# Two value blocks ahead of the query norm, half of the second values ahead of the scores, one weight-size spread in the norm's gap, the tail's scaling on two engines

## The chip, the cores and the metric

The kernel runs on the 8 cores of one Trainium2 chip. The batch of 32 sequences is split over them, 4 sequences of 32 rows to a core, and no core waits for another. The metric is the device time of the slowest core in microseconds (us). Engines are named as in the profile: PE (TensorE, matmuls; its weight loads are PEld), DVE (VectorE), ACT (ScalarE), POOL (GpSimd) and SP (SyncE, which here only issues DMAs).

## The reference

```python
# x: (32, 32, 256), cond: (32, 256)
def adaln_attn(x, emb):                        # 16 heads of 16
    scale, shift = split(emb @ W_emb + b_emb)
    xn = rms(x) * g * (1 + scale) + shift
    q, k, v = heads(xn @ W_qkv); q, k = rms(q) * g_q, rms(k) * g_k
    o = softmax(q @ k.T / 4) @ v
    return o + o @ W_out
def attn(x):                                   # 16 heads of 16, causal
    q, k, v = heads(x @ w_qkv.T + b_qkv)
    return softmax(causal(q @ k.T / 4)) @ v @ w_out.T + b_out
def block(x, t):                               # 16 heads of 128, FFN of 1024
    shift1, scale1, gate1, shift2, scale2, gate2 = split(t @ ada_w + ada_b, 6)
    x = x + gate1 * (mha(ln(x) * (1 + scale1) + shift1) @ out_w + out_b)
    return x + gate2 * (gelu((ln(x) * (1 + scale2) + shift2) @ w1 + b1) @ w2 + b2)
def bitlinear(x, w):
    s = 127 / max(max|x| over the row, 1e-5); ws = 1 / max(mean|w|, 1e-5)
    return (clip(round(x * s), -128, 127) / s) @ (clip(round(w * ws), -1, 1) / ws).T
def ffn(x):                                    # hidden width 704
    gate, up = split(bitlinear(rmsnorm(x) * norm_weight, w_gate_up))
    return bitlinear(relu(gate)**2 * up, w_down)
x = x + attn(adaln_attn(x, cond))
x = x + ffn(block(x, cond))
```

## The kernel before

Each core holds its 128 rows as one tile of 128 partitions. Each engine has one program written out by hand, in a fixed order; semaphores join them, and an instruction that waits holds up all that stands behind it on its engine. SP issues all weight loads at the start, in one list (`loads`): 18.6 MB in the order of use. What the change touches:

- **First attention (16 small heads).** `scores(1)` puts the scores in PSUM, `sum_queries` (in the middle of `scores(1)`) the sums of squared queries. ACT turns these into the queries' inverse norm `qr` with a logarithm and an exponential (`inverse_root`, lines 655 and 657), which waits for `qsum_made`. ACT also copies the values into the block-diagonal tile `vblk`, one copy for each of the 4 sequences (`fill_values`, line 668), and makes the softmax's exponentials (`pr`, line 693). DVE subtracts the row maximum (line 842), POOL scales one half of the scores by `qr` (line 293) and DVE the other (line 848); DVE transposes the result (`pT`, line 853), and PE multiplies it with the values (`head_out`, line 417).
- **Second attention.** PE makes the values `v_ps[1]` in three matmuls: a one-row matmul that adds the bias `b_v2` (line 454), ahead of `scores(2)`, and the two halves of the contraction (line 459) behind them.
- **Big attention in 4 groups of 4 heads.** For group `g`, PE runs `project_qk(g)` (keys and queries, line 327), `attend(g-1)` (line 537), then scores (`head_scores`, line 527) and `project_v(g)` (for the last group in that order, else values first), and `project_out(g-1)` (line 548). ACT keeps the keys and values, DVE the queries (`keep_q`, line 931), the softmax (`soft_heads`) and the attended heads (`keep_a`, line 969).
- **Weight sizes.** The quantised layer needs the mean of |w| for `w_gate_up` and `w_down`. ACT sums |w| along the rows into `wsum`. `sizes_spread(j)` on PE (line 568) adds up over the partitions with a matmul against ones, and `unit(j)` on DVE (lines 984 to 987 for j = 1) makes the scale. `quantise(piece, step)` on DVE rounds the weights: pieces 0 and 1 belong to the gate and up weights and need `unit(0)`, piece 2 belongs to the down weights and needs `unit(1)`. `sizes_spread(1)` stands ahead of `project_qk(3)`, `unit(1)` ahead of piece 1.
- **Second norm and FFN.** After `project_out(3)` (line 557) PE makes the `gate2` modulation and then 6 matmuls on a zero tile (`keep_warm`, line 333), while DVE and ACT do the norm; two transposes (line 480) and the FFN (lines 597 and 615) follow.
- **Tail.** DVE adds the FFN to the residual in two halves of 128 columns and multiplies by the norm's weight into `z` (lines 1035, 1037, 1058), ACT squares for the mean and makes `std` (line 781). DVE takes max|z| over 256 columns (line 1063), makes the step (1067, 1069) and rounds; PE transposes and multiplies by the gate and up weights (8 matmuls of line 327) into the hidden row of 704 columns. DVE multiplies it together (1093 to 1098), takes max|hid| in two halves (1102), makes the scale (1105, 1107), scales and rounds two pieces of 384 and 320 columns (1112, 1115); PE transposes each (634), DVE clips each (1118), PE multiplies by the down weights (640), DVE adds the residual (1123), and two DMAs store the result. Between these steps PE runs `keep_warm(10, 7)` and `keep_warm(13, 7)`.

## Time and profile before

| | |
|---|---|
| time before, median of 3 runs | 93.61 us (93.09 to 93.72) |
| the profiled execution: its own time | 92.63 us |
| its span, slowest core (core 5) | 90.7 us |
| span of the other cores | 89.9 to 90.5 us |
| mean granted TensorE clock of the cores | 0.987 to 1.000 |
| busy: PE, DVE, ACT, POOL | 81.9, 57.2, 33.2, 16.5 us |
| DMA | 18.78 MB, nearly all before 61 us |

The 1.9 us between the profiled execution's time and its span lie around the program on the cores. The "chain that ended last" in the profile follows back from the last instruction, at each step to what released it or to the instruction ahead on its engine; its shares say which engine's work sets the end. In rows of the timeline the columns are the start in us, the length in us, engine, line, operation, tiles written and read, shape and count; square brackets give the idle time of the engine just before and what ended it. Rows of several instructions give the span of all of them. Line numbers are those of the kernel before.

### The profile page before, as it was taken

The numbers are of one execution on the slowest core, as the hardware profiler recorded it, in microseconds if no ns is written. First come the engines' busy times: TensorE is split into PE (matmuls) and PEld (weight loads), VectorE is DVE, ScalarE is ACT, GpSimd is POOL, SyncE is SP. The second block draws the span as 40 slices with busy tenths as digits, with TensorE's granted clock in tenths as the row PEclk, the third lists the DMA queues.
The fourth block names the chain that finished last, engine by engine and source line by source line (L and its number), as shares of the span: only waits on it lengthen the run. The fifth ranks groups of instructions, "written<-read, shape, count | busy, mean of one in ns | idle before, by whom it ended". The sixth has DMA issues, their size and how long they took to land.

```text
span 90.7 us, 2053 instructions; the slowest of 8 cores (89.9 to 90.7 us)
## 1 busy us (share of the span) xinstructions
PE 81.9 (90%) x807; PEld 63.5 (70%) x807; DVE 57.2 (63%) x157; ACT 33.2 (37%) x83; POOL 16.5 (18%) x43
## 2 busy tenths in 40 slices
PE   5999989889988899999999999999998999959670
PEld 1587868678856697697699769966883999525140
DVE  0675058613866743286287779998768963787970
ACT  5120558433430414359506540503007585306000
POOL 6686406802400032000000000000000740000000
PEclk9999999999999999999999999999999999999995
DMA  1989989999999999999999999930000000000002
GB/s 43 165 240 327 263 255 347 399 315 359 325 305 363 337 336 329 341 369 331 298 385 345 320 314 347 314 141 4 0 0 0 7 0 0 0 0 0 4 0 58
DMA packets 4043, 18.78 MB, mean 207 GB/s; under 512 B 577, under 2 KB 962, under 8 KB 2754
## 3 DMA queue, kind: packets, MB, share of 16 engines
q1 hardware_dynamic: 3890, 18.59, 63.3%
q8 instruction: 6, 0.10, 0.5%
q10 hardware_dynamic: 144, 0.07, 0.3%
q14 instruction: 3, 0.02, 0.1%
HBM read 18.52 MB, written 0.13 MB: 206 GB/s over the span
## 4 chain that ended last, share of the span: by engine, by line
PE 69%; DVE 17%; ACT 5%; issue 5%; DVEq 0%; POOL 0%; POOLq 0%
PE ps L327 30%; PE ps L548 6%; PE ps L333 5%; PE ps L597 4%; PE ps L615 4%; PE ps L537 3%; ACT vblk L668 3%; PE ps L502 2%; PE ps L527 2%; PE ps L417 2%; PE ps L399 2%; PE ps L557 1%; PE ps L474 1%; PE ps L355 1%; PE ps L459 1%
## 5 line engine op out<-in xcount | busy, mean ns | idle before, releaser
L327 PE MATMUL ps<-xmT,w_qkv_g 128*128 128x128 f32 x112 | 13.4, 278 | 0.0
L333 PE MATMUL ps<-warm 128*128 128x512 bf16 x41 | 12.0, 434 | 1.1 <-POOL warm L253 1.1
L327 PEld LDWEIGHTS ps<-xmT,w_qkv_g 128*128 128x128 f32 x112 | 12.8, 192 | 0.1
L333 PEld LDWEIGHTS ps<-warm 128*128 128x128 bf16 x41 | 4.3, 108 | 5.5 <-issue 1.4
L735 ACT ACTIVATE kh<-ps,pack 128x128 f32<-128x128 f32 x16 | 4.6, 368 | 9.2 <-PE ps L327 7.2
L327 PE MATMUL ps<-w_qkv_g,xmT 128*128 128x512 f32 x16 | 7.6, 599 | 0.0
L316 POOL TENSOR_TENSOR xc<-mod,rows 128x256 f32<-128x256 f32 x1 | 1.4, 1430 | 33.3 <-DVE mod L875 33.3
L327 PE MATMUL ps<-ada_w,cond_rep 128*128 128x256 f32 (+1 forms) x28 | 6.4, 357 | 0.0
L548 PE MATMUL ps<-w_out,aT 128*128 128x256 f32 x24 | 5.9, 388 | 0.0
L931 DVE TENSOR_TENSOR qh<-ps,pack 128x512 f32<-128x512 f32 x4 | 2.8, 690 | 4.3 <-PE ps L327 4.3
L548 PEld LDWEIGHTS ps<-w_out,aT 128*128 128x128 f32 x24 | 4.4, 190 | 1.0 <-issue 0.5
L960 DVE STREAM_TRANSPOSE hpT<-hpr 32x128 f32<-32x128 f32 x16 | 4.8, 303 | 0.3
L327 PEld LDWEIGHTS ps<-ada_w,cond_rep 128*128 128x128 f32 x28 | 4.6, 192 | 0.5
L742 ACT ACTIVATE vh<-ps 128x512 f32<-128x512 f32 x4 | 2.4, 597 | 5.4 <-PE ps L327 5.4
L537 PE MATMUL ps<-hpT,vh 128*128 128x128 f32 x32 | 4.2, 275 | 0.0
L327 PEld LDWEIGHTS ps<-w_qkv_g,xmT 128*128 128x128 f32 x16 | 2.7, 190 | 2.0 <-issue 1.9
L655 ACT ACTIVATE rstd<-mv,eps 128x1 f32<-128x1 f32 x2 | 0.6, 295 | 9.4 <-DVE mv L901 9.4
L537 PEld LDWEIGHTS ps<-hpT,vh 128*128 128x128 f32 x32 | 4.0, 192 | 0.1
L597 PE MATMUL ps<-xmT,w_ff 128*128 128x128 f32 x32 | 3.8, 277 | 0.2 <-DVE xmT L913 0.2
L597 PEld LDWEIGHTS ps<-xmT,w_ff 128*128 128x128 f32 x32 | 3.6, 192 | 0.4 <-issue 0.4
L615 PE MATMUL ps<-w_ff,w_qkv 128*128 128x128 f32 x32 | 3.7, 275 | 0.0
L615 PEld LDWEIGHTS ps<-w_ff,w_qkv 128*128 128x128 f32 x32 | 3.7, 192 | 0.0
(190 smaller groups left out, 156.0 us busy)
## 6 DMA issues: line engine op xcount, KB each, us to landing
w_qkv_g<-in_w_qkv SPq DMA_DIRECT2D x4, 1536.0 KB, 28.2
w_out<-in_w_out SPq DMA_DIRECT2D x2, 1024.0 KB, 33.1
w_ff<-in_w_ff SPq DMA_DIRECT2D x2, 1024.0 KB, 39.9
ada_w<-in_ada_w SPq DMA_DIRECT2D x3, 512.0 KB, 11.1
wgu<-in_w_gate_up SPq DMA_DIRECT2D x1, 1408.0 KB, 26.8
rows<-in_rows SPq DMA_DIRECT2D x1, 1152.0 KB, 14.0
wdn<-in_w_down SPq DMA_DIRECT2D x1, 768.0 KB, 34.1
w_emb<-in_w_emb SPq DMA_DIRECT2D x2, 256.0 KB, 3.6
```

What stands on the lines that cost most here:

```text
L327: last = mm(dst, w, m, start=(k == 0), stop=(k == len(pairs) - 1))
L333: mm(ps[:, b, :], warm[:, :], warm[:, :].unsqueeze(1).broadcast_to([P, 4, P]), start=True, stop=True)
L399: last = mm(sc_ps[seq, g, k * 2 * T:(k + 1) * 2 * T], qT[pair, k, seq], kT2[pair, k, b, :, :].rearrange("p r t -> p (r t)"), start=(l == 1 ...
L537: last = mm(aT_by(g, h), vh[g % 2][:, h * DH:(h + 1) * DH], hpT[:, h, :], start=True, stop=True)
L548: last = mm(y3_ps, aT[g % 2][:, h, :], w_out[:, n, :], start=(n == 0), stop=(n == H - HG - 1))
L597: return mm(hf_ps[m], w_ff1[:, k, m * P:(m + 1) * P], xmT[:, k, :], start=(k == 0), stop=(k == KD - 1))
L615: last = mm(y4_ps[c], hT[:, m, :], w_ff2[:, m, COLS[c]], start=(m == 0), stop=(m == KF - 1))
L668: f(vblk[l - 1][seq, :, b, 0:HD], heads(v_ps[l - 1][seq, :]), ACT.Copy).then_inc(sem(f"vblk_made{l}"), 1)
L735: last = f(kh[g % 2][:, h, :], kh_ps[g % 2][:, h * N:(h + 1) * N], ACT.Identity, bias=qkv_b[:, n:n + 1])
L742: f(vh[g % 2][:, :], vh_ps, ACT.Copy).then_inc(sem("vh_kept"), 1)
L931: V.tensor_tensor(qh[g % 2][:, :, :], qh_ps[g % 2].rearrange("p (h n) -> p h n", n=N), qkv_b[:, g * HG:(g + 1) * HG].unsqueeze(2).broadcas ...
L960: last = V.transpose(hpT[seq, :, seq], hpr[seq, :, :])
```

## The change

- ACT fills two value blocks of the first attention ahead of `qr`, and two behind it, in place of one and three.
- Of the second attention's values, the first half of the contraction stands ahead of `scores(2)` and the bias behind them.
- `sizes_spread(1)` moves from ahead of `project_qk(3)` to behind the `gate2` modulation, into PSUM bank 3; `unit(1)` moves behind the keeping of `gate2`. The FFN's matmul into bank 3 now waits for `unit(1)`.
- In the tail max|z| is taken by halves of 128 columns. The floor of 1e-5 is folded into the scale of `std` (`LEAST`), and into an added column of `hid`, so that one reduction of 705 columns takes the place of two of 352 and a comparison. The division by 127 comes ahead of the reciprocal, so that scaling and adding the rounding constant are one instruction. For the second piece of 320 columns ACT does this one, while DVE does the first.
- `keep_warm` gets 9 and 12 matmuls in place of 10 and 13. POOL sets one more constant; semaphores of the constants are merged.

```diff
@@ tensor
-            loaded(pe, "in_b_v2")
             pe.wait_ge(sem("shift1_raw"), 1)
-            mm(v_ps[1], ones[0:1, :], b_v2[0:1, :], start=True, stop=False)
+            mm(v_ps[1], o2T[:, 0, :], w_qkv2[:, V1, 0, :], start=True, stop=False)
...
             scores(2)
-            for k in range(KD):
-                last = mm(v_ps[1], o2T[:, k, :], w_qkv2[:, V1, k, :], start=False, stop=(k == KD - 1))
-            last.then_inc(sem("v_made2"), 1)
+            loaded(pe, "in_b_v2")
+            mm(v_ps[1], ones[0:1, :], b_v2[0:1, :], start=False, stop=False)
+            mm(v_ps[1], o2T[:, 1, :], w_qkv2[:, V1, 1, :], start=False, stop=True).then_inc(sem("v_made2"), 1)
...
-                if g >= 2:
-                    pe.wait_ge(sem("wmean_made"), g - 1)
+                if g == 2:
+                    pe.wait_ge(sem("wmean_made"), 1)
...
-                mm(wsum_ps[:, cols], ones[:, :], wsum[:, cols], start=True, stop=True).then_inc(sem("wsum_spread"), 1)
+                mm(wsum_ps[j], ones[:, :], wsum[:, cols], start=True, stop=True).then_inc(sem("wsum_spread"), 1)
...
             for g in range(1, NG):
-                if g >= 2:
-                    sizes_spread(g - 2)
+                if g == 2:
+                    sizes_spread(0)
...
             ada(2, 2, 4).then_inc(sem("mod_made_gate2"), 1)
+            sizes_spread(1)
...
             for m in range(KF):
+                if HF_BANKS[m % 6] == 3:
+                    pe.wait_ge(sem("wmean_made"), 2)
...
-            keep_warm(10, 7)
+            keep_warm(9, 7)
...
-            keep_warm(13, 7)
+            keep_warm(12, 7)
@@ scalar
-            fill_values(1, 0, 1)
+            fill_values(1, 0, 2)
             act.wait_ge(sem("qsum_made"), 1)
             inverse_root(qr[:, :], qsum_ps.rearrange("p g k r -> p (g k r)"), HD, eps6, "qr_made")
-            fill_values(1, 1, B)
+            fill_values(1, 2, B)
...
-            f(q8[:, 0:1], q8[:, 0:1], ACT.Sqrt, bias=q8[:, 9:10], scale=1.0 / D).then_inc(sem("std3_made"), 1)
+            f(q8[:, 0:1], q8[:, 0:1], ACT.Sqrt, bias=q8[:, 9:10], scale=LEAST ** 2 / D).then_inc(sem("std3_made"), 1)
...
+            act.wait_ge(sem("consts_set"), ROUND_SET)
+            act.wait_ge(sem("hinv_made"), 1)
+            f(hid[:, HB * P:F], hid[:, HB * P:F], ACT.Identity, bias=round_to[:, :], scale=q8[:, 3:4]).then_inc(sem("h_scaled1"), 1)
@@ vector
-                if g >= 2:
-                    unit(g - 2)
                 if g == 2:
+                    unit(0)
                     quantise(0, 0)
...
             keep_mod(slice(2 * ADA + D, 3 * ADA), gate2_ps, "_gate2")
+            unit(1)
...
+                dve.wait_ge(sem("vector_steps"), at["z_made"])
+                mark("zmax_made", V.tensor_reduce(hmax2[:, c:c + 1], z[:, COLS[c]], AX.X, ALU.max, apply_absolute_value=True).then_inc(sem("vector_steps"), 1))
...
-            mark("zmax_made", V.tensor_reduce(col[S_ZMAX], z[:, :], AX.X, ALU.max, apply_absolute_value=True).then_inc(sem("vector_steps"), 1))
...
-            mark("xmax_made", V.tensor_scalar(col[S_MAX], col[S_STD], 1e-5, col[S_ZMAX], ALU.mult, ALU.max).then_inc(sem("vector_steps"), 1))
+            mark("xmax_made", V.tensor_scalar(col[S_MAX], hmax2[:, 0:1], hmax2[:, 1:2], col[S_STD], ALU.max, ALU.max).then_inc(sem("vector_steps"), 1))
...
-            for j in range(2):
-                half = slice(j * FH, (j + 1) * FH)
-                dve.wait_ge(sem("vector_steps"), at[f"hid_made{j}"])
-                mark(f"hmax_made{j}", V.tensor_reduce(hmax2[:, j:j + 1], hid[:, half], AX.X, ALU.max, apply_absolute_value=True).then_inc(sem("vector_steps"), 1))
...
-            mark("hcap_made", V.tensor_scalar(col[S_MAX], hmax2[:, 0:1], hmax2[:, 1:2], col[S_LEAST], ALU.max, ALU.max).then_inc(sem("vector_steps"), 1))
...
+            mark("hmax_made", V.tensor_reduce(hmax2[:, 0:1], hid[:, 0:F + 1], AX.X, ALU.max, apply_absolute_value=True).then_inc(sem("vector_steps"), 1))
...
+            mark("hpart_made", V.tensor_scalar(col[S_MAX], hmax2[:, 0:1], 1.0 / 127.0, None, ALU.mult).then_inc(sem("vector_steps"), 1))
...
+                if j == 0:
+                    mark("h_scaled0", V.tensor_scalar(hid[:, first:end], hid[:, first:end], col[S_INV], ROUND, ALU.mult, ALU.add
+                                                      ).then_inc(sem("vector_steps"), 1))
...
+                else:
+                    dve.wait_ge(sem("h_scaled1"), 1)
+                V.tensor_scalar(hq[:, first:end], hid[:, first:end], ROUND, None, ALU.subtract).then_inc(sem("hq_made"), 1)
```

How it moves work, at three places. Rows give the line, the operation, the tiles and the shape. On PE, from the scores of group 2 to the scores of group 3 and on to the norm, before:

```order
L527 MATMUL ps<-kh,qh 32x32 x16
L548 MATMUL ps<-w_out,aT 128x256 x4
L568 MATMUL ps<-wsum,ones 128x1
L327 MATMUL ps<-xmT,w_qkv_g 128x128 x16
L537 MATMUL ps<-hpT,vh 128x128 x4
L527 MATMUL ps<-kh,qh 32x32 x16
L327 MATMUL ps<-w_qkv_g,xmT 128x512 x2
L548 MATMUL ps<-w_out,aT 128x256 x4
L537 MATMUL ps<-hpT,vh 128x128 x4
L557 MATMUL ps<-w_out,aT 128x128 x8
L327 MATMUL ps<-ada_w,cond_rep 128x256 x2
L333 MATMUL ps<-warm 128x512 x6
```

and now (line numbers here are those of the changed kernel):

```order
L529 MATMUL ps<-kh,qh 32x32 x16
L550 MATMUL ps<-w_out,aT 128x256 x4
L330 MATMUL ps<-xmT,w_qkv_g 128x128 x16
L539 MATMUL ps<-hpT,vh 128x128 x4
L529 MATMUL ps<-kh,qh 32x32 x16
L330 MATMUL ps<-w_qkv_g,xmT 128x512 x2
L550 MATMUL ps<-w_out,aT 128x256 x4
L539 MATMUL ps<-hpT,vh 128x128 x4
L559 MATMUL ps<-w_out,aT 128x128 x8
L330 MATMUL ps<-ada_w,cond_rep 128x256 x2
L573 MATMUL ps<-wsum,ones 128x1
L336 MATMUL ps<-warm 128x512 x6
```

The matmul of `wsum` with `ones` has left its place ahead of the 16 matmuls of `project_qk(3)` and stands between the `gate2` modulation and the zero-tile matmuls.

On DVE, between the softmax of group 2 and the queries of group 3, before:

```order
L960 STREAM_TRANSPOSE hpT<-hpr 32x4x32 x4
L984 TENSOR_SCALAR wstat<-ps 128x1
L986 RECIPROCAL wstat<-wstat 128x1
L987 TENSOR_SCALAR wstat<-wstat 128x1
L996 TENSOR_SCALAR wgu<-wgu,wstat 128x1408
L1000 TENSOR_SCALAR w_qkv_g<-wgu 128x1408
L1004 TENSOR_SCALAR w_qkv_g<-w_qkv_g 128x1408
L931 TENSOR_TENSOR qh<-ps,pack 128x512
L969 TENSOR_TENSOR aT<-ps,pack 128x512
```

and now:

```order
L971 STREAM_TRANSPOSE hpT<-hpr 32x4x32 x4
L1007 TENSOR_SCALAR wgu<-wgu,wstat 128x1408
L1011 TENSOR_SCALAR w_qkv_g<-wgu 128x1408
L1015 TENSOR_SCALAR w_qkv_g<-w_qkv_g 128x1408
L942 TENSOR_TENSOR qh<-ps,pack 128x512
L980 TENSOR_TENSOR aT<-ps,pack 128x512
```

The three operations on `wstat` are gone here; they stand behind the keeping of `gate2`, ahead of piece 2.

On DVE in the tail, from the product that ends the hidden row to the last rounding, before:

```order
L1098 TENSOR_TENSOR w_qkv<-ps,w_qkv 128x352
L1102 TENSOR_REDUCE hmax<-w_qkv 128x1 x2
L1105 TENSOR_SCALAR q<-hmax,q 128x1
L1107 RECIPROCAL q<-q 128x1
L1112 TENSOR_SCALAR w_qkv<-w_qkv,q 128x384
L1115 TENSOR_SCALAR w_qkv_g<-w_qkv 128x384
L1112 TENSOR_SCALAR w_qkv<-w_qkv,q 128x320
L1115 TENSOR_SCALAR w_qkv_g<-w_qkv 128x320
```

and now:

```order
L1109 TENSOR_TENSOR w_qkv<-ps,w_qkv 128x352
L1113 TENSOR_REDUCE hmax<-w_qkv 128x1
L1115 TENSOR_SCALAR q<-hmax 128x1
L1117 RECIPROCAL q<-q 128x1
L1123 TENSOR_SCALAR w_qkv<-w_qkv,q 128x384
L1128 TENSOR_SCALAR w_qkv_g<-w_qkv 128x384
L1128 TENSOR_SCALAR w_qkv_g<-w_qkv 128x320
```

One reduction is left of two, and the scaling of the 320 columns is gone from DVE. At the end of ACT's program it stands now (`w_qkv` is the room of `hid` and `rg`):

```order
L792 ACTIVATE w_qkv<-ps 128x352 x2
L794 ACTIVATE w_qkv<-w_qkv 128x352
L797 ACTIVATE w_qkv<-w_qkv,round_to,q 128x320
L799 DMA out<-w_emb 128x128
```

## Rows read from the trace of the kernel before

**Rows 1.** The page: chain that ended last by engine; PE's granted clock by slices.
```profile
PE 69%; DVE 17%; ACT 5%; issue 5%; DVEq 0%; POOL 0%; POOLq 0%
...
PEclk9999999999999999999999999999999999999995
```

**Rows 2.** Timeline, SP's queue, the issue of group 2's weights.
```profile
12.82 1.22 SPq L244 DMA_DIRECT2D w_qkv_g<-in_w_qkv  x1
```

**Rows 3.** DMA view of that issue: KB, us from issue to landing.
```profile
w_qkv_g<-in_w_qkv SPq DMA_DIRECT2D x1, 1536.0 KB, 33.5
```

**Rows 4.** Timeline of core 0, PE at the start of group 2's projection.
```profile
46.29 1.16 PE L327 MATMUL ps<-xmT,w_qkv_g 128*128 128x128 f32 x8 [0.35 <-DMA w_qkv_g<-in_w_qkv]
```

**Rows 5.** The same place on core 5, the slowest.
```profile
46.33 3.84 PE L327 MATMUL ps<-xmT,w_qkv_g 128*128 128x128 f32 x32
```

**Rows 6.** Timeline, ACT ahead of the first softmax's exponentials.
```profile
13.73 0.27 ACT L655 ACTIVATE qr<-ps,eps 128x16 f32<-128x16 f32 x1 [1.00 <-PE ps L373]
...
14.28 1.21 ACT L668 ACTIVATE vblk<-ps 32x256 f32<-32x256 f32 x3
```

**Rows 7.** Source line 454: duration ns min/median/max, first and last start.
```profile
L454 PE MATMUL ps<-b_v,ones x2: 374/426/478, 21.5 to 21.8; 1*128 1x256 f32 x2
```

**Rows 8.** Timeline, PE in groups 2 and 3.
```profile
53.10 1.99 PE L548 MATMUL ps<-w_out,aT 128*128 128x256 f32 x8
...
55.07 3.82 PE L327 MATMUL ps<-xmT,w_qkv_g 128*128 128x128 f32 x32
...
59.91 0.46 PE L527 MATMUL ps<-kh,qh 128*32 128x32 f32 x32
...
62.12 1.89 PE L548 MATMUL ps<-w_out,aT 128*128 128x256 f32 x8
...
63.85 1.05 PE L537 MATMUL ps<-hpT,vh 128*128 128x128 f32 x8
```

**Rows 9.** Timeline, DVE from the moved operations to the queries of group 3.
```profile
56.38 0.16 DVE L984 TENSOR_SCALAR wstat<-ps 128x1 f32<-128x1 f32 x1
...
56.77 0.95 DVE L996 TENSOR_SCALAR wgu<-wgu,wstat 128x1408 f32<-128x1408 f32 x1
...
59.13 0.68 DVE L931 TENSOR_TENSOR qh<-ps,pack 128x512 f32<-128x512 f32 x1
```

**Rows 10.** Timeline, PE's first transpose behind the second norm.
```profile
69.41 0.59 PE L480 MATMUL ps<-ident,xmod 128*128 128x128 f32 x2 [0.16 <-DVE xmod L908]
```

**Rows 11.** Timeline, the tail: `std` on ACT, and DVE's operation that takes it up.
```profile
78.72 0.29 ACT L781 ACTIVATE q<-q 128x1 f32<-128x1 f32 x1
...
79.12 0.21 DVE L1067 TENSOR_SCALAR q<-q 128x1 f32<-128x1 f32 x1
```

**Rows 12.** Timeline, the tail: DVE from the hidden maximum to the second clip.
```profile
83.69 0.94 DVE L1102 TENSOR_REDUCE hmax<-w_qkv 128x1 f32<-128x352 f32 x2
84.67 0.27 DVE L1105 TENSOR_SCALAR q<-hmax,q 128x1 f32<-128x1 f32 x1
...
85.63 0.36 DVE L1115 TENSOR_SCALAR w_qkv_g<-w_qkv 128x384 bf16<-128x384 f32 x1
85.91 0.38 DVE L1112 TENSOR_SCALAR w_qkv<-w_qkv,q 128x320 f32<-128x320 f32 x1
...
86.32 0.33 DVE L1115 TENSOR_SCALAR w_qkv_g<-w_qkv 128x320 bf16<-128x320 f32 x1
...
87.08 0.36 DVE L1118 TENSOR_SCALAR w_qkv_g<-ps 128x384 bf16<-128x384 bf16 x1 [0.17 <-PE ps L634]
```

**Rows 13.** Groups of ACT by form: without a pointer operand, and with one.
```profile
L655 ACT ACTIVATE kr<-ps,eps 128x256 f32<-128x256 f32 x1 | 0.5, 473 | 0.6 <-PE ps L362 0.6
...
L786 ACT ACTIVATE w_qkv<-w_qkv 128x352 f32<-128x352 f32 x1 | 0.5, 497 | 0.0
```

**Rows 14.** Timeline, PE's zero-tile matmuls: the first of the kernel, and the tail's.
```profile
1.07 3.17 PE L333 MATMUL ps<-warm 128*128 128x512 bf16 x7 [1.07 <-POOL warm L253]
...
82.26 2.97 PE L333 MATMUL ps<-warm 128*128 128x512 bf16 x13
```

70 lines of the change are left out of this document (37 added, 33 removed).

## The prediction

> **What bounds the kernel now.** I read the chain that ended last first: 69% of the span is PE's, 17% DVE's, 5% ACT's [rows 1]. So the end is set mostly by PE's list, and in between by hand-overs from one engine to another. The change cuts hardly any PE work; it moves small pieces. For each piece the question is which wait ends last behind it, and whether what is gained there reaches the end. That is read from the timeline and from the DMA view.
>
> The DMA view gives the first answer. SP issues group 2's weights at 12.82 us [rows 2], and they land 33.5 us later [rows 3], at 46.32. Core 5, the slowest, starts its first matmul on them at 46.33 [rows 5]. Core 0 is ready for them earlier and waits 0.35 us for this transfer, until 46.29 [rows 4]. So at 46.3 us the slow cores meet a transfer whose issue no part of the change moves. Whatever is gained ahead of 46.3 becomes a longer wait there. Behind it no PE row of groups 2 and 3 shows a wait for a DMA [rows 8], so gains there count.
>
> **The change part by part.**
>
> Two value blocks ahead of `qr`. ACT is idle for 1.00 us ahead of the logarithm at 13.73 [rows 6]. Behind it stand three copies of together 1.21 us, about 0.38 apart after the first. One of them moves into the idle time, which hides it; if the query sums came 0.6 us sooner, it would delay `qr` by up to 0.38. The exponentials can start at most 0.38 sooner, and less where the scaling on POOL and DVE, which doesn't move, ends last. Bounds here: 0 to 0.38. All of it lies ahead of 46.3, so I take 0.
>
> Second values. One matmul stands ahead of the scores before and after, two behind them. The row of the one-row matmul shows 0.43 us for each of its two passes [rows 7], and the trace has no such matmul in the other place. A difference is between nothing and that, of either sign, and it too lies ahead of 46.3. I take 0. The wait for `b_v2` moves behind the scores; it was no wait at 21.5.
>
> The size spread out of group 3. On PE, from the first matmul of `project_out(1)` (53.10) to the first of `project_qk(3)` (55.07) there are 1.97 us with the spread in between. From `project_out(2)` (62.12) to what follows it (63.85) there are 1.73 without one [rows 8]. The spread thus holds PE for 0.24. The queries' matmuls end at 55.07 + 3.82 = 58.89 now, at 58.65 then. On DVE the three small operations take from 56.38 to 56.77, 0.39 [rows 9]. Behind them the rounding of piece 1 goes on without a gap to `keep_q(3)` at 59.13, so this starts at 58.74, when its input has been there for 0.09. The scores of group 3 start 0.10 behind its end (59.13 + 0.68 = 59.81, then 59.91), so at 59.52: a gain of 0.39. The lower bound is 0.24, PE's own share, if DVE's part were covered by something else. The stretch behind is PE's: from 59.91 to 63.85 it runs from one group to the next. I take 0.39.
>
> The spread in the norm's gap. PE is idle for 0.16 ahead of the first transpose at 69.41, which waits for DVE [rows 10]. The spread takes 0.24 there. By these rows it costs between 0 and 0.08; since a following PE instruction may start before the modelled end of the one ahead, I take 0. DVE does its 0.39 behind the keeping of `gate2`, where it only delays the rounding of piece 2. New is that the fourth FFN tile waits for it. Six matmuls of some 0.24 each (3.82/16) [rows 8] stand ahead of that tile, 1.4 us; a one-column operation of 0.16 [rows 9] will be done.
>
> The tail, first maximum. The last reduction is half as wide, and the operation behind it was started at 79.12. But `std` ends at 78.72 + 0.29 = 79.01 [rows 11], so that start hardly moves. The operation itself now takes two column operands, as line 1105 does at 0.27, in place of 0.21 [rows 12, 11]. I take a loss of 0.05; bounds: a loss of 0.06, a gain of 0.1.
>
> The tail, hidden maximum. Two reductions take 0.94 together, and the first begins at 83.69, before the last product is done [rows 12]. One reduction of 705 has to wait for it, about 0.1. No row shows one of this width. It takes at most the 0.94, and at least 0.75 if the fixed part of one operation is saved. I take 0.89 because the length goes with the columns: it ends 0.06 later. The comparison (0.27) becomes a one-column operation of 0.16 [rows 12, 9]. Together the reciprocal is 0.06 earlier, bounds 0 to 0.2.
>
> A rule of the Trainium skill bears on this. The row shows that the second scaling starts at 85.91, when the rounding ahead of it ends only at 85.99 [rows 12]: operations with no wait between them overlap by 0.08. The page "VectorE: DVE Perf Modes", section "Rules for kernel authors", says that fusing doesn't pay and that the number of operations counts, since each drains. By the fixed term of about 150 cycles that its section on the TRN2 errata gives, the merged reduction would save about 0.15; by the rows it saves nothing, for the overlap is given up.
>
> The tail, scaling shared. The second piece is rounded at 86.32 because DVE has to scale it from 85.91 [rows 12]. With ACT doing that, DVE rounds it at 85.91 - 0.06 = 85.85, if ACT is through by then, and ends 0.47 sooner. ACT starts at about 85.11 and so has 0.74. Its rows give 0.497 for 352 columns with constants only, and 0.473 for 256 columns with one operand per partition, where the operation has two [rows 13]. So it takes at least 0.47; with the operands I take 0.65. The upper bound is 0.95, twice the row, and would cost 0.2 of the gain. The page "ScalarE: Activation LUTs", section "What ACT_TABLE_LOAD costs", gives 186 ns + 0.833 ns a column + 93 ns for each such operand, here an estimated 0.64.
>
> What is late next: the first piece's rounding ends at 85.93; transposes and clip follow at the distance the second piece shows (from 86.65 to 87.08, 0.43), and 0.1 for a second semaphore. The first clip is at 86.46, the second 0.28 behind, at 86.74 in place of 87.08. The gain is 0.34, the 0.06 included.
>
> Fewer zero-tile matmuls, one more constant on POOL: nothing waits for either; cost 0 as long as the clock stays.
>
> **Sum.** 0 + 0 - 0.39 + 0 + 0.05 - 0.34 = -0.68. Against the profiled execution that is 92.63 - 0.68 = 91.95. The median of the runs is 0.98 above that execution, so I forecast 93.61 - 0.68 = 92.9 us, 0.7% less.
>
> **The rivals.**
>
> More arrives than that. If the weights land sooner in the timed runs, part of the 0.38 of the value blocks passes 46.3, and if the merged reduction takes 0.75, another 0.14 comes. For it: core 5 shows no idle time at 46.33. Against: core 0 does, and the metric takes the slowest core. Time: 92.9 - 0.2 - 0.14 = about 92.5.
>
> Half of it arrives. ACT's operation takes 0.95, and the spread overruns the gap by 0.08, and DVE's share in group 3 is covered (0.15). Time: 92.9 + 0.2 + 0.08 + 0.15 = 93.3. Any one of these is possible, all together less so.
>
> The change doesn't do what it says. If the slow cores are held by another transfer behind group 3, as by group 2's, and the tail's gain is eaten by semaphores, the time is 93.6. No row shows such a wait.
>
> The other side: the clock falls in the tail. The page shows a granted clock of 9 tenths or more (2.4 GHz) in all slices but the last, which has 5 (1.2 GHz) [rows 1]. The tail's last zero-tile block, 13 matmuls in 2.97, is what keeps PE at work while DVE computes; at the kernel's start 7 such matmuls take 3.17, 0.45 each in place of 0.23 [rows 14], which is the lower rate. If the clock falls before that block, with one matmul fewer ahead of it, its 12 matmuls run from 82.26 to 87.7. The transposes, due at about 86.1, come 1.6 late. Time: 92.9 + 1.6 = 94.5, slower by 1%. It decides from the point where the clock is low at 82.3; low only from 87 on costs a tenth or two. Against it: the block ahead is shorter by 0.23 only, and the gap grows by as much.
>
> **Chances.** Forecast 0.55; more 0.17; half 0.17; nothing 0.05; clock 0.06. The range 92.3 to 93.5 takes in the first three and leaves out the last two and some of the spread of the runs, which was 0.6 us for the kernel before. About 1% is what a measurement of this kernel can tell from no change. 1% below 93.61 is 92.67: the second case and a fifth of the first lie below it, 0.27. Above 94.5 lies 0.05, part of the clock's case. Within 1%: 0.68.
>
> **What would show it.** Right: the first matmul of group 2 still at 46.3, and core 0's wait for the weights longer; the scores of group 3 13.2 us behind it in place of 13.6; the transposes of the second norm still released by DVE; ACT's new operation at 0.6 to 0.7; the second clip some 0.3 to 0.4 sooner, counted from the last product. Wrong: a first matmul of group 2 earlier than 46.2 on the slowest core, an idle PE ahead of the fourth FFN tile, a rounding of the second piece that waits for ACT, a granted clock under 9 tenths before the last matmul.

## The result and the profile after

| | before | after |
|---|---|---|
| median | 93.57 us (92.65 to 95.67, 22 runs) | 92.81 us (92.29 to 103.23, 22 runs) |
| ratio after/before, 95% interval | | 0.9939 (0.9916 to 0.9963) |
| span, slowest core of the profiled execution | 90.7 us (core 5) | 91.0 us (core 0) |
| span, the other cores | 89.9 to 90.5 us | 89.6 to 90.1 us |

The ratio is 0.57 us of 93.57, with an interval from 0.35 to 0.79. (The 103.23 is one execution in which four cores ran at a mean clock of 0.83 to 0.88; ratios here and below leave out such executions and the milder ones of their kind, the mean spans below those over 97 us, and medians none.) The forecast was 0.68 us and 92.9 us. The profiled execution of after took 93.07 us; its slowest core is one that waited for a transfer, so the two traces are compared by distances between fixed points on the same core, not by their spans.

The page of after, chain that ended last by engine, and PE's granted clock by slices:

```profile
DMA 38%; PE 35%; SPq 12%; DVE 8%; issue 3%; ACT 1%; DVEq 0%
...
PEclk9999999999999999999999999999999999999995
```

Against [rows 1] PE's 69% has become 35%, and a DMA with 38% and SP's queue with 12% have come in. That looks like a new bound, and is not one. The chain follows back only the wait that ended last, and on core 0 that is the one ahead of group 2's projection, which core 0 of the kernel before had too [rows 4], with 0.35. Timeline of core 0, PE:

```profile
47.32 0.94 PE L330 MATMUL ps<-xmT,w_qkv_g 128*128 128x128 f32 x6 [0.79 <-DMA w_qkv_g<-in_w_qkv]
```

Core 5 shows the rest without that wait. PE's timeline, groups 2 and 3 and the second norm [rows 5, 8, 10]:

```profile
46.37 3.84 PE L330 MATMUL ps<-xmT,w_qkv_g 128*128 128x128 f32 x32
...
53.14 1.99 PE L550 MATMUL ps<-w_out,aT 128*128 128x256 f32 x8
54.97 3.73 PE L330 MATMUL ps<-xmT,w_qkv_g 128*128 128x128 f32 x32
...
59.59 0.46 PE L529 MATMUL ps<-kh,qh 128*32 128x32 f32 x32
...
67.47 0.28 PE L573 MATMUL ps<-wsum,ones 128*128 128x1 f32 x2
...
69.09 0.59 PE L482 MATMUL ps<-ident,xmod 128*128 128x128 f32 x2
```

The scores of group 3 start 13.22 behind group 2 instead of 13.58. From `project_out(1)` to `project_qk(3)` PE needs 1.83 instead of 1.97, and for the queries and keys behind it 3.73 instead of 3.82: 5.56 for 5.79 together. `keep_q(3)` starts 0.10 behind their end (54.97 + 3.73 = 58.70, then 58.80 below), before 0.24 (58.89, then 59.13). The transposes come 9.50 behind those scores, as before, with the spread's matmul now between them.

DVE's timeline [rows 9]: what stood at 56.38 is gone from group 3 and found behind the second norm, where it runs while PE is in the FFN.

```profile
56.42 0.95 DVE L1007 TENSOR_SCALAR wgu<-wgu,wstat 128x1408 f32<-128x1408 f32 x1
...
58.80 0.69 DVE L942 TENSOR_TENSOR qh<-ps,pack 128x512 f32<-128x512 f32 x1
...
70.25 0.15 DVE L995 TENSOR_SCALAR wstat<-ps 128x1 f32<-128x1 f32 x1
```

ACT's timeline, the first attention [rows 6]: the idle time ahead of `qr` is 0.58 instead of 1.00, and the first exponential starts 3.60 behind the copy of the queries (11.65) instead of 4.02. The second gains only 0.09, as it now waits for DVE's scaling. The last row is that of before.

```profile
12.51 0.79 ACT L676 ACTIVATE vblk<-ps 32x256 f32<-32x256 f32 x2
13.88 0.27 ACT L663 ACTIVATE qr<-ps,eps 128x16 f32<-128x16 f32 x1 [0.58 <-PE ps L376]
...
15.25 0.42 ACT L701 ACTIVATE pr<-sc 128x256 f32<-128x256 f32 x1
15.89 0.42 ACT L701 ACTIVATE pr<-sc 128x256 f32<-128x256 f32 x1 [0.22 <-DVE sc L859]
...
15.52 0.72 ACT L693 ACTIVATE pr<-sc 128x256 f32<-128x256 f32 x2
```

PE's weight loads, the second attention. The matmuls of [rows 7] now stand behind the scores. "issue" is time in which the engine waited for nothing that the profile shows:

```profile
23.00 0.29 PEld L461 LDWEIGHTS ps<-b_v,ones 1*128 1x128 f32 x2
23.63 0.30 PEld L462 LDWEIGHTS ps<-w_qkv,o2T 128*128 128x128 f32 x2 [0.33 <-issue]
```

The tail on DVE, ACT and PE [rows 11, 12, 13]:

```profile
78.40 0.29 ACT L789 ACTIVATE q<-q 128x1 f32<-128x1 f32 x1
...
78.80 0.27 DVE L1078 TENSOR_SCALAR q<-hmax,q 128x1 f32<-128x1 f32 x1 [0.22 <-ACT q L789]
...
82.99 0.52 DVE L1109 TENSOR_TENSOR w_qkv<-ps,w_qkv 128x352 f32<-128x352 f32 x1
83.60 0.89 DVE L1113 TENSOR_REDUCE hmax<-w_qkv 128x1 f32<-128x705 f32 x1
...
84.97 0.65 ACT L797 ACTIVATE w_qkv<-w_qkv,round_to,q 128x320 f32<-128x320 f32 x1 [2.09 <-DVE q L1117]
...
85.37 0.62 DVE L1128 TENSOR_SCALAR w_qkv_g<-w_qkv 128x384 bf16<-128x384 f32 x2
...
86.24 0.62 DVE L1131 TENSOR_SCALAR w_qkv_g<-ps 128x384 bf16<-128x384 bf16 x2 [0.25 <-PE ps L642]
...
86.65 0.84 PE L648 MATMUL ps<-w_qkv_g 128*128 128x128 bf16 x12 [0.27 <-DVE w_qkv_g L1131]
...
87.44 0.61 DVE L1136 SCALAR_TENSOR_TENSOR w_emb<-ps,q,x 128x128 f32<-128x128 f32 x2 [0.39 <-PE ps L648]
```

Counted from the last product, the start of the residual operation is at 4.45 (87.44 - 82.99), before at 4.70 (87.95 - 83.25). The rows of before that this takes, which did not stand ahead of the prediction:

```profile
83.25 0.53 DVE L1098 TENSOR_TENSOR w_qkv<-ps,w_qkv 128x352 f32<-128x352 f32 x1
...
86.97 1.04 PE L640 MATMUL ps<-w_qkv_g 128*128 128x128 bf16 x12
...
87.95 0.61 DVE L1123 SCALAR_TENSOR_TENSOR w_emb<-ps,q,x 128x128 f32<-128x128 f32 x2 [0.32 <-PE ps L640]
```

**The whole by stages.** The timeline gives six fixed points on every core: ACT's copy of the first queries (11.50 on core 5 of before), the start of group 2, the scores of group 3, the first transpose of the second norm, the first matmul on the gate and up weights, and the end of the last residual operation. The distances agree between the cores of one kernel to within 0.1 us, most to within 0.03, where the core's mean granted clock is 0.985 or more and no wait for a DMA stands in between:

| stage | before | after | difference |
|---|---|---|---|
| queries' copy to group 2 | 34.76 | 34.68 | -0.08 |
| to the scores of group 3 | 13.58 | 13.21 | -0.37 |
| to the second norm's transpose | 9.50 | 9.50 | 0.00 |
| to the gate and up matmuls | 11.66 | 11.71 | +0.05 |
| to the end | 7.49 | 7.24 | -0.25 |
| sum | | | -0.65 |

### The profile page after: what moved, and what is told of

Read it like the earlier page. It is cut to its first block, busy times and chain, and to the rows that moved or that the text cites. A ratio compares the mean times of both kernels' runs of the same rounds, so it can differ in the third digit from the quotient of the medians.

```text
span 91.0 us, 2049 instructions; the slowest of 8 cores (89.6 to 91.0 us)
## 1 busy us (share of the span) xinstructions
PE 81.6 (90%) x805; PEld 63.3 (70%) x805; DVE 56.8 (62%) x156; ACT 33.9 (37%) x84; POOL 15.9 (17%) x44
## 4 chain that ended last, share of the span: by engine, by line
DMA 38%; PE 35%; SPq 12%; DVE 8%; issue 3%; ACT 1%; DVEq 0%
DMA w_qkv_g<-in_w_qkv 38%; PE ps L330 14%; SPq L246 12%; PE ps L603 4%; PE ps L550 4%; PE ps L623 4%; PE ps L559 2%; PE ps L539 2%; PE ps L336 1%; DVE hmax L1113 1%; PE ps L529 1%; PE ps L648 1%; DVE w_qkv L1109 1%; DVE w_qkv L1104 1%; DVE w_qkv L1106 1%
## 5 line engine op out<-in xcount | busy, mean ns | idle before, releaser
L336 PE MATMUL ps<-warm 128*128 128x512 bf16 x39 | 11.5, 437 | 1.1 <-POOL eps L257 1.1
L319 POOL TENSOR_TENSOR xc<-mod,rows 128x256 f32<-128x256 f32 x1 | 0.7, 728 | 33.8 <-DVE mod L886 33.8
```

The lines of the kernel that those rows point to most:

```text
L336: mm(ps[:, b, :], warm[:, :], warm[:, :].unsqueeze(1).broadcast_to([P, 4, P]), start=True, stop=True)
```

## The experiments

Twelve kernels ran, in three groups of four. Each was timed beside the kernel before on its chip. Since only 0.2 to 0.3% can be told by the time, two finer measures stand beside it: the stage distances above, and the mean span of those cores whose granted clock was 0.985 or more, over the timed executions (36 to 232 values for a kernel, error about 0.1 us or less; 20 values and 0.16 for the kernel in which one engine scales).

### The four parts alone

**The spread alone** (kernel before plus this):

```diff
-                if g >= 2:
-                    sizes_spread(g - 2)
+                if g == 2:
+                    sizes_spread(0)
...
             ada(2, 2, 4).then_inc(sem("mod_made_gate2"), 1)
+            sizes_spread(1)
...
-                if g >= 2:
-                    unit(g - 2)
                 if g == 2:
+                    unit(0)
...
+            unit(1)
             for step in range(3):
                 quantise(2, step)
```

> Only the spread is moved: the one-column matmul and the three DVE steps of unit(1) leave group 3 for the gap of the second norm; all else as before. Theory of the prediction: group 3's first score matmul stands 0.36 us closer to the start of group 2's projection (the two profiles showed 13.58 before and 13.22 after), the norm's gap costs nothing, nothing later takes it back, so the time is 0.36 us shorter, a ratio of about 0.996. Rival one, PE bounds group 3: only PE's share of the spread, 0.14 us, comes out, ratio 0.9985. Rival two, the norm's gap pays: the three DVE steps (0.39 us) stand ahead of the second norm's product, and the ratio is 1.000.

Measured: 93.31 us against 93.97, ratio 0.9964 (0.9934 to 0.9994); mean core span 90.17 against 90.59. Group 2 to the scores of group 3: 13.20 to 13.22 on all eight cores, and 9.50 from there to the transpose; the last two stages are 11.65 to 11.66 and 7.49 on the four cores at full clock, as before. Timeline of core 5, PE:

```profile
46.47 3.82 PE L327 MATMUL ps<-xmT,w_qkv_g 128*128 128x128 f32 x32
...
59.67 0.46 PE L527 MATMUL ps<-kh,qh 128*32 128x32 f32 x32
...
69.17 0.59 PE L480 MATMUL ps<-ident,xmod 128*128 128x128 f32 x2
```

By the stages all of it arrives, and both rivals are out; the interval of the ratio alone would still allow the first rival's 0.9985. That rival's 0.14 for PE's share is also too small, as the half `unit(1)` below shows.

**The tail alone:**

```diff
-            mark("zmax_made", V.tensor_reduce(col[S_ZMAX], z[:, :], AX.X, ALU.max, apply_absolute_value=True).then_inc(sem("vector_steps"), 1))
+                mark("zmax_made", V.tensor_reduce(hmax2[:, c:c + 1], z[:, COLS[c]], AX.X, ALU.max, apply_absolute_value=True).then_inc(sem("vector_steps"), 1))
...
+            f(hid[:, HB * P:F], hid[:, HB * P:F], ACT.Identity, bias=round_to[:, :], scale=q8[:, 3:4]).then_inc(sem("h_scaled1"), 1)
...
-                mark(f"hmax_made{j}", V.tensor_reduce(hmax2[:, j:j + 1], hid[:, half], AX.X, ALU.max, apply_absolute_value=True).then_inc(sem("vector_steps"), 1))
...
+            mark("hmax_made", V.tensor_reduce(hmax2[:, 0:1], hid[:, 0:F + 1], AX.X, ALU.max, apply_absolute_value=True).then_inc(sem("vector_steps"), 1))
```

> Only the tail is changed: two separate maxima of z, the factor 1e-5 in the square root, one reduction over 705 columns, the division by 127 folded in, the second piece's scaling on ACT, and 9 and 12 warm matmuls in place of 10 and 13. The prediction put the sum of these terms at -0.29 us (+0.05 for the first maximum, -0.34 from the hidden row on). The two profiles gave -0.19: from the end of the FFN to the last residual operation +0.06 at the step, then -0.25. Theory now: -0.19 us, ratio 0.998. Rival, the clock: with fewer warm matmuls the granted clock falls in the tail and the time is not shorter, ratio 1.000 or above.

Measured: 93.73 us against 93.97, ratio 1.0008 (0.9985 to 1.003), so the time neither shows the 0.19 us nor, at its lower end, quite allows it; mean core span 90.42 against 90.59, -0.17. On the two cores that kept their clock, the last two stages are 11.72 and 7.24, exactly those of the whole change. The rival is considered below.

**The value blocks alone:**

```diff
-            fill_values(1, 0, 1)
+            fill_values(1, 0, 2)
...
-            fill_values(1, 1, B)
+            fill_values(1, 2, B)
```

> Only the two value blocks are filled ahead of the queries' inverse norm. Theory of the prediction: the first attention may end up to 0.1 us sooner, but group 2's projection starts when its weights land, at about 46.3 us on every slow core, so the first matmul of group 2 only shows a longer wait for the DMA and the time is the same: ratio 1.000. Rival: the slowest core is not bound by that landing and the gain arrives, -0.1 us or more, ratio 0.999.

Measured: 93.54 us against 93.97, ratio 0.9977 (0.9948 to 1.0006); mean core span 90.35 against 90.59. Six cores reach group 2 34.64 to 34.67 behind the queries' copy, without a wait for the weights, 0.10 sooner than before; one waits 0.32, and one stands at 34.82. Core 2, ACT and then PE:

```profile
11.21 0.38 ACT L679 ACTIVATE qT<-ps 128x256 f32<-128x256 f32 x1
...
45.86 1.36 PE L327 MATMUL ps<-xmT,w_qkv_g 128*128 128x128 f32 x10
```

So the gain is 0.10, and it passes 46.3 wherever the core does not wait. The time can't tell -0.1 from 0, but the trace contradicts "absorbed".

**The second values alone:**

```diff
-            loaded(pe, "in_b_v2")
-            mm(v_ps[1], ones[0:1, :], b_v2[0:1, :], start=True, stop=False)
+            mm(v_ps[1], o2T[:, 0, :], w_qkv2[:, V1, 0, :], start=True, stop=False)
...
-            for k in range(KD):
-                last = mm(v_ps[1], o2T[:, k, :], w_qkv2[:, V1, k, :], start=False, stop=(k == KD - 1))
+            loaded(pe, "in_b_v2")
+            mm(v_ps[1], ones[0:1, :], b_v2[0:1, :], start=False, stop=False)
+            mm(v_ps[1], o2T[:, 1, :], w_qkv2[:, V1, 1, :], start=False, stop=True).then_inc(sem("v_made2"), 1)
```

> Only the second attention's values are reordered: the first full matmul of the values ahead of the scores, the one-row bias matmul and the second full matmul behind them. Theory: behind the scores the one-row matmul holds up the weight load of the matmul that follows it, so the values' copies start about 0.2 us later behind the start of the scores (2.30 us in place of 2.11 in the two profiles) and the scores themselves 0.1 us sooner; group 2 absorbs the rest, ratio 1.000. Rival: the values come sooner, as half of their work is gone from behind the scores.

Measured: 93.68 us against 93.97, ratio 0.9984 (0.9948 to 1.0019); mean core span 90.51 against 90.59. On the five cores without a wait for the weights group 2 starts 34.78 to 34.82 behind the queries' copy, against 34.76: this part costs about 0.04. Core 5, ACT, the second softmax:

```profile
24.07 0.37 ACT L667 ACTIVATE vblk<-ps 32x256 f32<-32x256 f32 x1 [0.24 <-PE ps L459]
```

The scores started at 21.77, so the copy comes 2.30 behind them, as expected, and has to wait for PE.

### Does the landing of group 2's weights set the slowest core?

The prediction's main claim. In the changed kernel and in the kernel before, the load of the third modulation matrix was cut in two (in the latter the constants' semaphores are merged as well, as in the changed kernel):

```diff
-            ("in_ada2", ada_w[:, 2, :, :], a["ada_w"][2]),
+            ("in_ada2", ada_w[:, 2, :, 0:2 * P], a["ada_w"][2][:, :, 0:2 * P]),
...
             ("in_w_qkv_g2", w_qkv[2][:, :, :, :], a["w_qkv"][2]),
+            ("in_ada2g", ada_w[:, 2, :, 2 * P:4 * P], a["ada_w"][2][:, :, 2 * P:4 * P]),
```

> The changed kernel, with the load of the third modulation matrix split in two: its gate2 half (256 KB, used only behind the attention, at about 66 us) is issued behind group 2's weights, so that these land earlier by the time of 256 KB, about 0.8 us at the 330 GB/s of the DMA row. Theory of the landing (the prediction's): the slowest core is the one that waits for these weights (0.79 us on core 0 in the profile of the changed kernel), so no core shows that wait any more and the time falls by 0.2 to 0.4 us against the changed kernel, ratio to the kernel before about 0.991. Rival, the first loads set the slowest core: the wait disappears from the traces, but the slowest core is one whose first projection started late, and the time stays, ratio 0.994.

> The kernel before with the same split load. Theory of the landing: here 3 of 8 cores waited 0.18 to 0.35 us for group 2's weights; without it every core starts group 2 34.75 us behind ACT's copy of the queries, and the time falls by 0.1 to 0.3 us, ratio 0.997 to 0.999. Rival: 1.000, the slowest core (core 5 of the profile) showed no wait.

> The changed kernel once more, on the same chip as the two with the split load, as their reference: 0.994 of the kernel before. On cores at the full clock group 2 should start 34.68 us behind ACT's copy of the queries, where no wait for the weights stands, against 34.75 before, and 41.67 us should lie between the start of group 2 and the end of the last residual operation, against 42.23 before.

| | median | ratio to before (93.06) | mean core span (before 90.54) |
|---|---|---|---|
| changed, load split | 92.43 | 0.9933 (0.9895 to 0.9972) | 90.02 |
| before, load split | 93.20 | 0.9986 (0.9953 to 1.002) | 90.53 |
| changed, again | 92.44 (6 runs) | 0.9894 (0.9843 to 0.9944) | 89.96 |

In the two profiles with the split load no row at group 2 names a wait for a DMA, and neither the median nor the mean core moves. In the third profile core 2, its slowest, waits 0.24 us there. The slowest core of the changed kernel with the split load, core 5, did not start late either: it lost its time at another transfer, and reached group 2 35.58 behind its queries' copy, where the others need 34.67 to 34.89. PE:

```profile
18.13 1.10 PE L331 MATMUL ps<-ada_w,cond_rep 128*128 128x256 f32 x4 [1.39 <-DMA ada_w<-in_ada_w]
```

So the landing theory has no support as an account of the median: the 0.2 to 0.4 us that it gave the changed kernel do not come (92.43 beside 92.44 us). But the times alone do not refute it: 0.991 and 0.994 both lie inside the interval of the first ratio, and 0.997 and 1.000 inside that of the second. A single execution can hang on that landing: in four of the ten profiles without the split load the slowest core is one that waited 0.65 to 1.69 us for these weights. In four others it is the latest or second latest to copy its queries, one of these at a mean clock of 0.96; the last two ran at 0.96 to 0.97 and were not late. The rival thus holds in part. An example is the slowest core of the kernel before with the split load (core 7, span 91.3). It starts its first key projection at 9.29, because the last step of the first norm waited for the embedding's shift weights:

```profile
8.79 0.61 DVE L822 SCALAR_TENSOR_TENSOR xn<-ps,pack,xn 128x128 f32<-128x128 f32 x2 [1.52 <-PE ps L328]
...
9.29 0.91 PE L356 MATMUL ps<-xn,w_qkv 128*128 128x128 f32 x6
...
47.02 1.25 PE L328 MATMUL ps<-xmT,w_qkv_g 128*128 128x128 f32 x9
```

From its queries' copy (12.27) to group 2 there are 34.75, as on the others: what was lost at the start is carried to the end.

**A combined version,** from the changed kernel: the split load, the second values as before, and the hidden maximum in two reductions, the second with the least value in it:

```diff
+            mark("hmax_first", V.tensor_reduce(hmax2[:, 0:1], hid[:, first], AX.X, ALU.max, apply_absolute_value=True).then_inc(sem("vector_steps"), 1))
...
-            mark("hmax_made", V.tensor_reduce(hmax2[:, 0:1], hid[:, 0:F + 1], AX.X, ALU.max, apply_absolute_value=True).then_inc(sem("vector_steps"), 1))
+            mark("hmax_made", V.tensor_reduce(hmax2[:, 1:2], hid[:, FH:F + 1], AX.X, ALU.max, apply_absolute_value=True).then_inc(sem("vector_steps"), 1))
...
-            mark("hpart_made", V.tensor_scalar(col[S_MAX], hmax2[:, 0:1], 1.0 / 127.0, None, ALU.mult).then_inc(sem("vector_steps"), 1))
+            mark("hpart_made", V.tensor_scalar(col[S_MAX], hmax2[:, 0:1], hmax2[:, 1:2], 1.0 / 127.0, ALU.max, ALU.mult).then_inc(sem("vector_steps"), 1))
```

> The changed kernel with three edits: the split load; the second attention's values again as before (the one-row matmul ahead of the scores); and the hidden row's maximum again in two reductions, the first of 352 columns as soon as its product is there, the second of 353 with the least value in it, joined by one operation that also divides by 127. Theory: the first reduction no longer waits behind the last product (it started 0.61 us behind that product's start, with two halves 0.44), the pair ends about 0.1 us sooner, the joining operation takes 0.05 to 0.1 more than 0.15, so the tail is 0.0 to 0.1 shorter than the changed kernel's; the second attention is 0.05 shorter; together with the split load 0.99 of the kernel before. Rival: the fixed part of a second reduction eats the overlap and the tail is longer by 0.1.

Measured: 92.57 us against 93.06, ratio 0.9939 (0.9903 to 0.9975); mean core span 89.85, against 89.96 for the changed kernel. The queries' copy to group 2 takes 34.65 and the last stage 7.18 to 7.19. Timeline of core 6, DVE:

```profile
82.85 0.53 DVE L1111 TENSOR_TENSOR w_qkv<-ps,w_qkv 128x352 f32<-128x352 f32 x1
83.29 0.51 DVE L1113 TENSOR_REDUCE hmax<-w_qkv 128x1 f32<-128x352 f32 x1
83.72 0.51 DVE L1116 TENSOR_REDUCE hmax<-w_qkv 128x1 f32<-128x353 f32 x1
```

Two reductions end 1.38 behind the start of the last product, the merged one 1.50 (83.60 + 0.89 - 82.99). So merging them cost 0.12, and undoing it gives 0.06 at the end. By the stages this version is 0.09 us ahead of the changed kernel; the times can't show it. The split load has a price of its own: on core 5 PE waits 0.29 us for group 3's weights, which now stand behind one more transfer, and group 2 to the scores of group 3 takes 13.76 there, 13.20 to 13.22 on the others.

### Where the three larger terms come from

**Half of `unit(1)` moved**, from the kernel before: is group 3 held by DVE or by PE?

```diff
+                if j == 0:
+                    unit_scale(0)
+
+            def unit_scale(j):
                 dve.wait_ge(sem("wmean_made"), j + 1)
                 mark("wscale_made", V.reciprocal(wstat[:, 2 + j:3 + j], wstat[:, j:j + 1]).then_inc(sem("vector_steps"), 1))
...
+            unit_scale(1)
             for step in range(3):
                 quantise(2, step)
```

> The kernel before, with two of the three small DVE operations of unit(1) (the reciprocal and the step) moved from group 3 to the second norm's gap. PE's part stays as before: the spread's matmul remains in group 3, and so does the mean that frees its bank. Theory: the scores of group 3 wait for DVE's chain of roundings, so two thirds of DVE's 0.39 us come out though PE's list is unchanged: from the start of group 2's projection to group 3's scores 13.58 - 0.25 = 13.33 us. Rival, PE bounds that stretch: 13.58 as before. One look at the trace decides; the distance was 13.55 to 13.59 on every core of the kernel before.

Measured: 13.42 us on six cores and 13.44 on the other two, where before it was 13.56 to 13.59: a gain of 0.14 to 0.15 with PE's list untouched. (One execution: 93.99 us, with a core that waited 1.69 us for group 2's weights.) Core 2, DVE and then PE:

```profile
56.29 0.16 DVE L984 TENSOR_SCALAR wstat<-ps 128x1 f32<-128x1 f32 x1
56.48 0.95 DVE L1000 TENSOR_SCALAR wgu<-wgu,wstat 128x1408 f32<-128x1408 f32 x1
...
58.89 0.69 DVE L931 TENSOR_TENSOR qh<-ps,pack 128x512 f32<-128x512 f32 x1
...
54.84 0.28 PE L568 MATMUL ps<-wsum,ones 128*128 128x1 f32 x2
54.98 3.82 PE L327 MATMUL ps<-xmT,w_qkv_g 128*128 128x128 f32 x32
```

So DVE's chain set this stretch in the kernel before, but not for long. DVE gave up 0.20 us: one operation alone takes 0.19 from its start to the next (56.29 to 56.48), all three 0.39. Not all of it arrives, as `keep_q(3)` now waits for PE: it starts 0.09 behind the end of the queries' matmuls (54.98 + 3.82 = 58.80, then 58.89), on all eight cores. The same 0.09 stands in the kernels with the whole spread moved, on all cores, and 0.24 to 0.25 in those with nothing of it moved. Of DVE's 0.39, then, 0.15 can arrive (0.24 - 0.09) while PE's list stays as it is. The rest of the 0.37 is PE's own share: with the spread out, its queries end 0.22 to 0.23 sooner behind `project_out(1)` (5.56 for 5.79). Either move alone would by these rows have brought less: DVE's alone 0.15, PE's alone, which no run has, nothing.

**One engine scales**, from the changed kernel: DVE scales both pieces again.

```diff
-            f(hid[:, HB * P:F], hid[:, HB * P:F], ACT.Identity, bias=round_to[:, :], scale=q8[:, 3:4]).then_inc(sem("h_scaled1"), 1)
...
-                if j == 0:
-                    mark("h_scaled0", V.tensor_scalar(hid[:, first:end], hid[:, first:end], col[S_INV], ROUND, ALU.mult, ALU.add
+                if True:
+                    mark(f"h_scaled{j}", V.tensor_scalar(hid[:, first:end], hid[:, first:end], col[S_INV], ROUND, ALU.mult, ALU.add
```

> The changed kernel with DVE scaling both pieces of the hidden row (the operation on ACT is gone; all else of the tail stays). Theory: DVE's second scaling takes 0.36 us ahead of the second rounding, so the second clip comes 0.3 to 0.4 us later; the last residual operation comes 0.25 to 0.3 later, since in the changed kernel PE's twelve matmuls in a row had already taken some of what the clip gained. From the first matmul on the gate and up weights to the end: 7.24 + 0.3 = 7.5 us, as before the change (7.49); ratio to the kernel before 0.997. Rival, the second clip isn't what the end waits for: 7.24 as in the changed kernel.

Measured: 93.75 us (4 runs) against 93.62, no ratio; mean core span 90.39 against 90.49. The last stage is 7.48 to 7.50 on the cores at full clock. Core 1, DVE:

```profile
82.77 0.52 DVE L1106 TENSOR_TENSOR w_qkv<-ps,w_qkv 128x352 f32<-128x352 f32 x1
...
86.60 0.36 DVE L1126 TENSOR_SCALAR w_qkv_g<-ps 128x384 bf16<-128x384 bf16 x1 [0.17 <-PE ps L642]
...
87.47 0.61 DVE L1131 SCALAR_TENSOR_TENSOR w_emb<-ps,q,x 128x128 f32<-128x128 f32 x2 [0.32 <-PE ps L648]
```

The clip stands 3.83 and the residual 4.70 behind the last product, both as in the kernel before. So all of the tail's 0.25 us is ACT's scaling, and the merged reduction, the dropped comparison and the folded division come to nothing together.

**The bias last**, from the changed kernel:

```diff
+            mm(v_ps[1], o2T[:, 1, :], w_qkv2[:, V1, 1, :], start=False, stop=False)
             loaded(pe, "in_b_v2")
-            mm(v_ps[1], ones[0:1, :], b_v2[0:1, :], start=False, stop=False)
-            mm(v_ps[1], o2T[:, 1, :], w_qkv2[:, V1, 1, :], start=False, stop=True).then_inc(sem("v_made2"), 1)
+            mm(v_ps[1], ones[0:1, :], b_v2[0:1, :], start=False, stop=True).then_inc(sem("v_made2"), 1)
```

> The changed kernel with the second values' last two matmuls exchanged: the second full matmul behind the scores, then the one-row bias matmul. Theory of the hold-up: the weight load that follows a one-row matmul starts 0.33 us late; here it is that of the next accumulation (x biased), so its row shows the 0.33 and the full matmul's row none. The values are complete 0.0 to 0.1 us sooner than in the changed kernel. Rival: the 0.33 belongs to the full matmul (its data or its place behind the scores) and stays with it.

Measured: 93.19 us (3 runs) against 93.62, no ratio. Core 1, PE's weight loads:

```profile
22.07 0.30 PEld L460 LDWEIGHTS ps<-w_qkv,o2T 128*128 128x128 f32 x2
22.70 0.29 PEld L462 LDWEIGHTS ps<-b_v,ones 1*128 1x128 f32 x2 [0.33 <-issue]
23.33 0.52 PEld L467 LDWEIGHTS ps<-ident,pack 128*128 128x128 f32 x4 [0.33 <-issue]
```

The hold-up moved with the one-row matmul, so it is its own; but now it stands twice, at the change to one row and at the change back. Group 2 starts 34.67 to 34.72 behind the queries' copy on the cores without a wait, as in the changed kernel: nothing is gained.

### A version that was meant to be faster

The combined version, with the embedding's weights issued by ACT at the start, in parallel to SP's list:

```diff
+            for name, dst, src in loads[1:3]:
+                act.dma_start(dst, src).then_inc(sem(name), 16)
             nc.scalar.preload_act_table_set("natural_log_exp_and_others")
...
-            for name, dst, src in loads:
+            for name, dst, src in loads[:1] + loads[3:]:
                 sp.dma_start(dst, src).then_inc(sem(name), 16)
```

> The combined version (ratio 0.994, slowest core 90.5 us in the mean) with one more edit: the loads of w_scale and w_shift are issued by ACT, ahead of its table load, instead of by SP, so that SP's list moves up by 0.9 us. Theory, that the first loads set the slowest core: the projection of the keys, which started between 8.1 and 9.5 us in the profiles, starts 0.2 to 0.5 us sooner, and the whole program with it, since every core reaches group 2 34.65 us behind the copy of the queries: ratio 0.990. Rival: the transfers are limited by the DMA engines, not by the issue, and the ratio stays 0.994; or ACT's table load is late and the first norm with it.

Measured: 94.37 us against 93.62, ratio 1.0093 (1.0062 to 1.0125); mean core span 91.25 against 90.49. Core 5, DVE's first operation:

```profile
4.19 0.16 DVE L816 TENSOR_TENSOR kscale<-pack 128x1 f32<-128x1 f32 x1 [4.19 <-DMA pack<-in_pack]
```

The first input starts this operation at 4.27 in the mean of the eight cores, in the other thirteen profiles at 3.25 to 3.66; the queries are copied at 12.93 in the mean, with the combined version at 11.44. The transfers now run side by side, and the first, on which all waits, comes 0.6 to 1.0 us late. The rest of the 1.5 us comes behind it. On four of the eight cores most of PE's matmuls on the embedding's weights start 0.21 us apart; on the other four most are 0.11 apart, and so on every core of the other thirteen profiles. On those four PE had been idle for 0.57 to 1.01 us ahead of the norm's first matmul, but so it had on three of the others. 0.21 is about twice the distance, as at half the clock, though the granted clock reads 1.00 there; what brought it on is not shown. The experiment failed as an improvement, and it shows what a late start costs: the 1.5 us lost ahead of 13 us arrive whole at group 2, which starts 34.65 to 34.66 behind the copy as ever.

## Why the prediction was right, and where it was not

The time (92.9 forecast, 92.81 measured) and the sign came out; by the ratio the gain is 0.57 us, by the stages 0.65, for 0.68. That the sum came out so closely is in part luck: the tail brought 0.09 less than forecast, and the part ahead of group 2, put at nothing, brought 0.08. The terms one by one:

- **Spread out of group 3:** forecast -0.39, measured -0.37 in the stages, and -0.34 us by the ratio of the part alone. PE's own share, forecast at 0.24, is 0.22 to 0.23, though not where it was looked for: 0.14 of it lies between `project_out(1)` and `project_qk(3)`, the rest in the projection behind. What the prediction had wrong is the wait. It let DVE carry the whole 0.39, with PE's share as a lower bound, and saw `keep_q(3)` start when its input had been there for 0.09. That 0.09 is the time from PE's last matmul to DVE's start, so PE ends the stretch now, and 0.15 + 0.22 is all that can come out. That this is so near to DVE's 0.39 is luck.
- **Spread in the norm's gap:** 0 forecast, 0.00 measured.
- **First maximum:** +0.05 forecast, +0.05 to +0.06 measured, by the mechanism given: `std` ends 0.11 ahead of the operation (78.40 + 0.29, then 78.80), and the operation takes 0.27.
- **Hidden maximum:** -0.06 forecast, nothing measured. The reduction took its 0.89, but started 0.61 behind the start of the last product, where the first of the two reductions had started 0.44 behind it (83.69 - 83.25). The forecast allowed 0.1 for this. It was the one step at which a rule and a row were weighed. The Trainium skill's "VectorE: DVE Perf Modes", "Rules for kernel authors", says that fusing doesn't pay, and that the number of operations should be kept small. The combined version bears out the first: two reductions are 0.12 faster than one. It goes against the second at this place. In length the merged reduction saves 0.05 (0.89 for 0.94), where the estimate from that page's fixed term was 0.15.
- **Scaling shared:** ACT's operation was estimated at 0.65 and takes 0.65. The clip came 0.32 sooner (86.24 + 0.27 = 86.51, that is 3.51 behind the product, for 3.83), close to the 0.34. The failed step is the last one, the unwritten one that the whole 0.34 reaches the end: only 0.25 does. Before, PE's twelve last matmuls took 1.04 with a pause for the second clip. Now they start behind the first clip (86.65), which came only 0.06 sooner (86.24 - 82.99 = 3.25 for 86.56 - 83.25 = 3.31), and run through in 0.84, and the residual waits for them. The 0.06 and the 0.20 of the pause make up the 0.25.
- **Value blocks and second values:** "Whatever is gained ahead of 46.3 becomes a longer wait there" failed. It was read from one core's row and given to the slowest core, whose own row [rows 5] showed no wait. Nor is the landing fixed at 46.3: where a core waits, the wait ends between 45.67 us (core 3 of before) and 47.92 (core 7 of the half `unit(1)`). In the profiles without the split load 0 to 3 cores of 8 wait there, and the others pass the gain on; taking the wait away did not move the median. The upper bound of the blocks was off too: the first exponential comes 0.42 sooner, not at most 0.38, but the second, which waits for DVE, by 0.09. The price was small only because the gain was: -0.10 from the blocks and +0.04 from the values.

The rival "more arrives" was right that a gain from the blocks passes 46.3, with half of its 0.2; it does so on the cores that don't wait, whether the weights land sooner or not. "Nothing" is refuted by the ratio and the stages; "half of it" (93.3, a ratio of 0.9967) lies just outside the interval, and the stages decide against it. "The clock falls in the tail": it does fall on some cores, in the first and the third group of runs, with either kernel. Beside the tail-only kernel (59 of 96 core values under 0.975) the kernel before shows 150 of 256. In the second group, whose chip has the same number as that of the first, no kernel shows one, so neither the kernel nor the chip's number explains it, and its cause stays open. Nothing points to the two zero-tile matmuls left out; a difference of up to ten in a hundred between the shares can't be excluded, so the tail's 1.0008 stays without a full account.

## What to carry to other kernels

Read a wait on the core that sets the metric, and on all cores, before calling it an absorber; a chain that names a DMA on the slowest core of one execution doesn't say that the median depends on it. Where two engines' chains end within a tenth or two of each other, work out both limits: here taking work from DVE alone gave 0.15, from DVE and PE together 0.37. Split a span into stages between fixed points: distances repeat to a few hundredths of a microsecond across cores and chips, where the ratio of whole times carries an interval of 0.3% to either side. When a gain is handed to the next engine, ask what that engine then does in one piece.
